# A two-layer attention and expert kernel: the last turn, product, output and store per tile of 128 tokens, and the softmax maxima moved by direct transfers

**Profile.** One profiled execution on the slowest core, in us unless ns is written; L12 is line 12 of the kernel. 1 busy time (PEld: TensorE's weight loads), 2 busy tenths in 40 slices (PEclk: granted clock), 3 DMA queues, 4 the chain that ended last, 5 costly groups with the idle time before them and its releaser, 6 DMA issues.

```text
span 151.2 us, 3396 instructions; the slowest of 8 cores (147.9 to 151.2 us)
## 1 busy us (share of the span) xinstructions
PE 142.8 (94%) x1222; PEld 116.6 (77%) x1222; DVE 113.7 (75%) x306; ACT 110.5 (73%) x222; POOL 78.9 (52%) x100
## 2 busy tenths in 40 slices
PE   6799979999999999999999999698999999999993
PEld 4488877898998998979666855374556989998882
DVE  2579757875798689978686676743788899999983
ACT  3157638274998396657989999299999979698650
POOL 8800999524699427999980520003900359357600
PEclk9999999999999999999999999999999999999999
DMA  5995133878000000000000000000000000000002
GB/s 93 117 357 213 42 83 88 224 263 275 9 0 0 4 0 2 5 9 7 0 0 4 0 0 13 11 2 4 0 4 0 0 0 4 0 0 2 4 0 69
DMA packets 3954, 7.22 MB, mean 48 GB/s; under 512 B 609, under 2 KB 2146, under 8 KB 3810
## 3 DMA queue, kind: packets, MB, share of 16 engines
q1 hardware_dynamic: 3522, 6.75, 16.0%
q10 hardware_dynamic: 416, 0.26, 0.6%
HBM read 5.11 MB, written 0.33 MB: 36 GB/s over the span
## 4 chain that ended last, share of the span: by engine, by line
PE 71%; ACT 7%; DMA 6%; DVE 4%; POOL 4%; issue 3%; SPq 2%; DVEq 0%; ACTq 0%; POOLq 0%
PE ps L506 15%; PE ps L572 6%; PE ps L483 6%; ACT probs L749 5%; PE ps L636 5%; PE ps L522 5%; PE ps L484 4%; PE ps L487 4%; PE ps L619 4%; PE ps L563 3%; PE ps L389 2%; DMA qk_st<-squares 2%; DMA scr_m<-mpt 2%; DMA qk_st<-scr_m 2%; PE ps L494 2%
## 5 line engine op out<-in xcount | busy, mean ns | idle before, releaser
L1035 DVE TENSOR_REDUCE smax<-ps 128x2 f32<-128x1024 f32 x32 | 38.3, 1222 | 15.3 <-PE ps L522 15.3
L749 ACT ACTIVATE probs<-ps 128x1024 f32<-128x1024 f32 x32 | 30.9, 1036 | 3.3 <-PE ps L563 3.0
L506 PE MATMUL ps<-w_sb,hid 128*128 128x128 f32 x256 | 31.6, 278 | 0.0
L506 PEld LDWEIGHTS ps<-w_sb,hid 128*128 128x128 f32 x256 | 29.7, 192 | 1.1 <-issue 0.7
L709 ACT ACTIVATE hid<-ps 128x512 f32<-128x512 f32 x32 | 18.7, 604 | 10.4 <-PE ps L487 9.6
L720 ACT ACTIVATE part_y<-ps,cw 128x128 f32<-128x128 f32 x64 | 18.2, 376 | 7.1 <-PE ps L506 4.2
L483 PE MATMUL ps<-x_hi,w_hi 128*128 128x256 f32 x64 | 20.1, 315 | 0.0
L878 POOL TENSOR_TENSOR z<-z,part_y 128x256 f32<-128x256 f32 x16 | 11.7, 732 | 14.3 <-ACT part_y L720 10.3
L484 PE MATMUL ps<-x_hi,w_lo 128*128 128x256 f32 x64 | 17.9, 279 | 0.0
L487 PE MATMUL ps<-x_lo,w_hi 128*128 128x256 f32 x64 | 17.9, 279 | 0.0
L572 PE MATMUL ps<-probs,v_aug 128*32 128x256 f32 x256 | 16.7, 384 | 0.0
(11 more groups left out here) (224 smaller groups left out, 296.7 us busy)
## 6 DMA issues: line engine op xcount, KB each, us to landing
c_second<-in_second SPq DMA_DIRECT2D x1, 1028.0 KB
w_sb<-in_w SPq DMA_DIRECT2D x1, 768.0 KB, 10.2
probs<-in_w SPq DMA_DIRECT2D x1, 512.0 KB, 8.8
qk_st<-scan SPq DMA_DIRECT2D x4, 128.0 KB, 3.0
qk_st<-scan SPq DMA_DIRECT2D x8, 64.0 KB, 2.4
qk_st<-squares SPq DMA_DIRECT2D x8, 64.0 KB, 2.7
probs<-in_v SPq DMA_DIRECT2D x1, 512.0 KB, 4.6
v_sb<-in_v SPq DMA_DIRECT2D x1, 512.0 KB, 6.7
```

Of the source, the lines that this page charges most:

```text
L506: i = e.matmul(bank[:, at_:at_ + P], slot[:, m * HS + t * P:m * HS + (t + 1) * P], w2_sb[:, 2 * (c % E0) + m, :], start=m == 0, stop=m == 1)
L749: a(probs[:, v % PROBS].rearrange("p (u c) n -> p u (c n)", u=2), pair_of("s", v), ACT.Exp, scale=float(HD) ** -0.5).then_inc(w.p_ok, 1)
L1035: e.tensor_reduce(smax[:, t, at_:at_ + HJ + 1:HJ], pair_of("unit", n), AX.X, ALU.max).then_inc(w.max_ok, 1)
```

**Old kernel.**

| | before |
|---|---|
| device time, median of 3 (lowest to highest) | 152.47 us (152.12 to 153.68) |
| the profiled execution's own time | 152.99 us |
| span in its profile, slowest core (all cores) | 151.2 us (147.9 to 151.2) |
| busy: PE, PEld, DVE, ACT, POOL | 142.8, 116.6, 113.7, 110.5, 78.9 us |
| chain that ended last: PE, ACT, DMA, DVE, POOL | 71%, 7%, 6%, 4%, 4% |
| granted TensorE clock | full in all 40 slices |

**Reference program.**

```python
x = L0_attn_q                                   # (8, 512, 128)
xn = layernorm(x)
s = L0_attn(xn)                                 # 16 heads of 8, softmax over 512 keys
g = silu(L0_ffn(xn))                            # 8 experts of 256, two loops, routed
x = x + s * g
xn = layernorm(x)
s = L1_attn(xn)                                 # below
g = silu(L1_ffn(xn))                            # 8 experts of 128, top 2, relu squared
x = x + s * g

def L1_attn(x):
    magnitude = sigmoid(x @ W_mag.T + b_mag) * 5.0
    weighted = magnitude * x
    mem_r, mem_i = cumsum(weighted * cos_phi), cumsum(weighted * sin_phi)
    acc_mag = cumsum(magnitude)
    # read out with the phase phi + x @ W_q.T + b_q, scaled by 1 / sqrt(acc_mag)
    context = concat([x * cos_phi, x * sin_phi, retrieved_r, retrieved_i])
    h = gelu(layernorm(context) * ln_g + ln_b @ W1.T + b1)
    return x + h @ W2.T + b2
```

**Change tried.** The maxima go from `mpt` straight into the query stack in four transfers per half (one for each of the four stacked groups `j`), without the DRAM tensor `scr_m`; the rows of `smax` and `mp` are laid out to match, `neg` takes two operations instead of three, and a score step waits only for the two transfers that it reads. `gT` and `mlpa` hold two PSUM banks each, one for a tile of 128 tokens; the transposition, its copy, the product, the output and the store are done and signalled per tile. The order lists of all engines and many bank numbers are new: of them the parts behind step `s.12` are shown.

```diff
-PAIRED = ("unit", "s", "hida")
+PAIRED = ("unit", "s", "hida", "gT", "mlpa")
...
 PE_ORDER = """
...
     s.12@0 mpt.1@4 pv.8@7 pv.9 s.13@3 s.14@5 pv.10 pv.11 cols@1 s.15@3 pv.12@0 pv.13 pv.14 pv.15 s.16@2 s.17@4 s.18@6
-    att.0@0 s.19@4 s.20@1 s.21@6 pv.16@3 pv.17 pv.18 pv.19 s.22@4 s.23@0 yT.0@7 pv.20@3 lg1.0@5 mag.0@4 s.24@6 s.25@0
-    pv.21 pv.22 s.26@4 s.27@6 pv.23 pv.24@2 s.28@0 s.29@3 pv.25 pv.26 pv.27 s.30@0 q.0@5 s.31@3 pv.28@7 pv.29 pv.30
-    pv.31 att.1@5 f.0.0@6 f.0.1@1 f.0.2@3 warm.6@5 tick.4@4 y2.0.0@0 yT.1@3 f.0.3@2 mag.1@1 lg1.1@3 q.1@2 y2.0.1@4
-    y2.0.2@1 f.1.0@5 hida.0@3 f.1.1@2 hidb.0 f.1.2@0 st.0@7 hida.1@5 f.1.3@0 y2.0.3@7 y2.1.0@2 y2.1.1@4 y2.1.2@3
-    hidb.1 st.1@4 gT.0@2 mlpa.0@7 mlp.0 y2.1.3@3 gT.1@5 mlpa.1@6 mlp.1 warm.7@3 tick.5@7
+    att.0@0 s.19@4 s.20@2 pv.16@1 pv.17 s.21@4 s.22@6 pv.18 pv.19 pv.20@0 yT.0@3 s.23@4 s.24@6 lg1.0@2 q.0@1 s.25@2
+    s.26@4 pv.21 pv.22 pv.23 f.0.0@1 mag.0@0 s.27@6 s.28@3 pv.24@2 s.29@0 pv.25 pv.26 s.30@3 s.31@6 pv.27 pv.28@3
+    pv.29 pv.30 pv.31 att.1@4 f.0.1@7 tick.4@3 f.0.2@3 tick.5@2 y2.0.0@0 f.0.3@5 warm.6@1 yT.1@7 y2.0.1@4 q.1@0
+    lg1.1@1 mag.1@7 f.1.0@6 hida.0@2 f.1.1@5 f.1.2@7 y2.0.2@4 hidb.0 f.1.3@1 y2.0.3@0 y2.1.0@4 y2.1.1@5 st.0@1
+    hida.1@6 hidb.1 st.1@4 y2.1.2@1 y2.1.3@0 gT.0@2 mlpa.0@4 mlp.0 gT.1@6 mlpa.1@2 mlp.1 warm.7@0
 """
...
 ACT_ORDER = """
...
-    exp.21 exp.22 yT.0 exp.23 tg.0 exp.24 exp.25 exp.26 exp.27 exp.28 exp.29 exp.30 exp.31 sqrt.0 turns.0 relu.0.0
-    square.0.0 relu.0.1 relu.0.2 square.0.1 yT.1 relu.0.3 tg.1 square.0.2 part.0.0 part.0.1 square.0.3 squares.0
-    relu.1.0 square.1.0 relu.1.1 turns.1 relu.1.2 sqrt.1 square.1.1 gelu.0 square.1.2 part.1.0 part.1.1 squares.1
-    relu.1.3 gT.0 square.1.3 mix.0 gelu.1 gT.1 mix.1
...
+    exp.19 exp.20 exp.21 exp.22 yT.0 exp.23 exp.24 exp.25 exp.26 relu.0.0 tg.0 exp.27 exp.28 exp.29 exp.30 exp.31
+    sqrt.0 turns.0 relu.0.1 square.0.0 square.0.1 relu.0.2 part.0.0 square.0.2 yT.1 part.0.1 relu.0.3 tg.1 square.0.3
+    relu.1.0 turns.1 square.1.0 sqrt.1 relu.1.1 relu.1.2 square.1.1 square.1.2 squares.0 relu.1.3 part.1.0 square.1.3
+    squares.1 part.1.1 mix.0 gelu.0 gT.0 gelu.1 gT.1 mix.1
 """
...
 DVE_ORDER = """
...
-    max.24 max.25 max.26 max.27 max.28 o.0 gate.0 max.29 max.30 max.31 neg.1 o.1 mpt.1 norm.0 gate.1 o.2 norm.1 w1g
-    o.3 norm.2 norm.3 x1.0 o.4 yn.0 sg.0 norm.4 acc.0 split.0 wc.0 o.5 rank.0 o.6 norm.5 norm.6 phase.0 residue.0 o.7
-    norm.7 cw2.0 x1.1 scan.0 yn.1 rot_a.0 recip.0 sg.1 split.1 phase.1 rot_b.0 mem.0 residue.1 wc.1 scan.1 rank.1
-    acc.1 cw2.1 var.0 rot_a.1 rot_b.1 ga.0 recip.1 mem.1 last.0.2 last.0.3 var.1 last.1.2 ga.1 mix.0 last.1.3 out.0
+    max.24 max.25 max.26 max.27 max.28 o.0 max.29 max.30 max.31 neg.1 o.1 mpt.1 norm.0 gate.0 gate.1 o.2 norm.1 w1g
+    o.3 norm.2 norm.3 x1.0 yn.0 o.4 sg.0 norm.4 split.0 phase.0 o.5 norm.5 rank.0 residue.0 wc.0 acc.0 o.6 scan.0
+    norm.6 o.7 norm.7 cw2.0 x1.1 recip.0 yn.1 rot_a.0 split.1 sg.1 phase.1 rot_b.0 wc.1 mem.0 residue.1 scan.1 acc.1
+    last.0.2 rot_a.1 rank.1 cw2.1 rot_b.1 recip.1 mem.1 var.0 last.0.3 ga.0 var.1 last.1.2 mix.0 ga.1 last.1.3 out.0
     mix.1 out.1
 """
...
             for h in range(HALVES):
                 e.wait_ge(w.mpt_ok, h + 1)
-                e.dma_start(scr_m[h], mpt[:, h, :].bitcast(F32)).then_inc(m_out[h], 16)
-                e.wait_ge(m_out[h], 16)
-                src = scr_m[h].rearrange("(p g j) n -> p g j n", p=PIECES, g=RG)
-                for p in range(PIECES):
-                    e.dma_start(q_st[SPARE + 4 * p:P:32, :, span(h)].bitcast(F32), src[p]).then_inc(shifted[h], 16)
-
-            for h in range(HALVES):
-                e.wait_ge(w.out_ok, h + 1)
-                e.dma_start(out[:, span(h), :].rearrange("o (t p) d -> p (o t) d", p=P), outb[:, tspan(h), :]
-                            ).then_inc(stored, 16)
-            e.wait_ge(stored, 16 * HALVES)
+                for j in range(HJ):
+                    e.dma_start(q_st[SPARE:P:32 // PIECES, j, span(h)].bitcast(F32),
+                                mpt[RG * PIECES * j:RG * PIECES * (j + 1), h, :].bitcast(F32)).then_inc(shifted[h][j // 2], 16)
+
+            for t in range(NT):
+                e.wait_ge(w.out_ok, t + 1)
+                e.dma_start(out[:, t * P:(t + 1) * P, :].rearrange("o p d -> p (o d)"), outb[:, t, :]).then_inc(stored, 16)
+            e.wait_ge(stored, 16 * NT)
...
                 if kind == "s":
                     v, pair = at[0], pair_of(*step)
                     h, q, kt = v // TILES2, v % TILES2 // NT, v % NT
-                    if q == 0 and kt == 0:
-                        e.wait_ge(shifted[h], 16 * PIECES)
+                    if q < 2 and kt == 0:
+                        e.wait_ge(shifted[h][q], 16 * 2)
...
                 if kind == "gT":
-                    e.wait_ge(w.ge_ok, HT * (h + 1))
-                    for c in range(2):
-                        for t in tiles(h):
-                            at_ = c * HS + t % HT * P
-                            i = e.transpose(bank[:, at_:at_ + P], ga[:, t, c * P:(c + 1) * P], ident)
-                    i.then_inc(w.gT_ps, 1)
+                    pair = pair_of(*step)
+                    for t in tiles(h):
+                        e.wait_ge(w.ge_ok, t + 1)
+                        for c in range(2):
+                            i = e.transpose(pair[:, t % HT, c * P:(c + 1) * P], ga[:, t, c * P:(c + 1) * P], ident)
+                        i.then_inc(w.gT_ps, 1)
                 if kind == "mlpa":
                     e.wait_ge(second_in, 32)
                     e.wait_ge(w.yT_ok, h + 1)
-                    e.matmul(bank[:, 0:HS].rearrange("p (t d) -> p t d", t=HT), ones[0:1, :],
-                             rows_sb[:, G1:G1 + D].unsqueeze(1).to_broadcast([1, HT, D]), start=True, stop=False)
-                    for t in tiles(h):
-                        e.matmul(bank[:, t % HT * P:(t % HT + 1) * P], yT[:, t * P:(t + 1) * P], ident,
-                                 start=False, stop=False)
+                    pair = pair_of(*step)
+                    for t in tiles(h):
+                        e.matmul(pair[:, t % HT, 0:D], ones[0:1, :], rows_sb[:, G1:G1 + D], start=True, stop=False)
+                    for t in tiles(h):
+                        e.matmul(pair[:, t % HT, 0:D], yT[:, t * P:(t + 1) * P], ident, start=False, stop=False)
                 if kind == "mlp":
-                    bank = bank_of("mlpa", h)
-                    e.wait_ge(w.gT_ok, h + 1)
-                    for t in tiles(h):
+                    pair = pair_of("mlpa", h)
+                    for t in tiles(h):
+                        e.wait_ge(w.gT_ok, t + 1)
                         for c in range(2):
-                            i = e.matmul(bank[:, t % HT * P:(t % HT + 1) * P], gT[:, c, t * P:(t + 1) * P], w2m[:, c, :],
-                                         start=False, stop=c == 1 and t == tiles(h)[-1])
-                    i.then_inc(w.mlp_ps, 1)
+                            i = e.matmul(pair[:, t % HT, 0:D], gT[:, c, t * P:(t + 1) * P], w2m[:, c, :],
+                                         start=False, stop=c == 1)
+                        i.then_inc(w.mlp_ps, 1)
...
                 if kind == "gT":
-                    e.wait_ge(w.gT_ps, h + 1)
-                    e.copy(gT[:, :, span(h)], bank_of("gT", h).rearrange("p (c n) -> p c n", c=2)).then_inc(w.gT_ok, 1)
+                    for t in tiles(h):
+                        e.wait_ge(w.gT_ps, t + 1)
+                        e.copy(gT[:, :, t * P:(t + 1) * P],
+                               pair_of("gT", h)[:, t % HT, 0:2 * P].rearrange("p (c n) -> p c n", c=2)).then_inc(w.gT_ok, 1)
 
         @block.gpsimd
         def _(e):
@@ -1031,17 +1027,16 @@
                     n = at[0]
                     e.wait_ge(w.s1_ps, n + 1)
                     a, t, j = n % 2, n // ROUND_UNITS * HT + n // 2 % HT, n % ROUND_UNITS // 4
-                    at_ = 2 * HJ * a + j
-                    e.tensor_reduce(smax[:, t, at_:at_ + HJ + 1:HJ], pair_of("unit", n), AX.X, ALU.max
+                    at_ = RG * j + 2 * a
+                    e.tensor_reduce(smax[:, t, at_:at_ + 2], pair_of("unit", n), AX.X, ALU.max
                                     ).then_inc(w.max_ok, 1)
                 if kind == "neg":
                     h, = at
                     e.wait_ge(w.max_ok, ROUND_UNITS * (h + 1))
-                    m2 = mp[:, tspan(h), :]
-                    link(ts(mneg[:, tspan(h), :], smax[:, tspan(h), :], -1.0, None, ALU.mult))
-                    link(e.tensor_copy(m2[:, :, 0:H], mneg[:, tspan(h), :]))
-                    tt(m2[:, :, H:2 * H], mneg[:, tspan(h), :], m2[:, :, 0:H].bitcast(F32), ALU.subtract
-                       ).then_inc(w.mp_ok, 1)
+                    m2 = mp[:, tspan(h), :].rearrange("p t (x q) -> p t q x", q=PIECES)
+                    m1 = smax[:, tspan(h), :]
+                    link(ts(m2[:, :, 0], m1, -1.0, None, ALU.mult))
```

(52 more changed lines are left out.)

**Estimate beforehand.** TensorE was taken to set the pace for most of what lies between the second half's maxima and the end. Terms -1.7 - 0.2 - 0.3 + 0.1 = -2.1 us gave 150.4 us, range 148.8 to 152.3 us.

**Effect.** New time over old: 1.0171, so slower.

| | before | changed |
|---|---|---|
| device time, median (lowest to highest), 4 runs each | 152.31 us (152.12 to 153.68) | 155.16 us (154.67 to 155.87) |
| ratio of the times, 95% interval | | 1.0171 (1.0093 to 1.025) |
| spans of the 8 cores in the profiled execution | 147.9 to 151.2 us | 149.2 to 154.1 us |

A forecast was written before the change was run, and what follows sets the result against it.

The forecast's parts named there:

- shorter exchange of maxima: Second half's maxima: direct transfers remove the wait before its first score product, giving back TensorE idle time, 1.7 us less.
- shorter tail: After the last product: 0.2 us off the last tile's two operations, 0.3 us off a store of half the size.
- filler product: One filler product now stands inside the list rather than at its end, 0.1 us more.
- the first one: Opening claim: the change acts only at the second half's maxima and the end; TensorE paces most of what lies between.
- The way to the other side: Between both halves' transpositions, y2.1.3 no longer fills; TensorE waits about 3.5 us: 153.9 us. Slower by over 1%: 0.08.

**Why the prediction was wrong.**

The forecast was 150.4 us, from a shorter exchange of maxima (-1.7 us), a shorter tail (-0.5 us) and a filler product (+0.1 us). Measured: 155.16 us, 1.7% above the kernel before.

**The step that failed** is the first one, that the change acts at two places, the maxima of the second half and the end. The new order lists of the first 60 us were put at nothing, without a reason, and they cost the whole loss: with two edits of them undone and all else of the change kept, the kernel takes 152.42 us, 2.7 us less, a ratio of 1.0003 (0.9962 to 1.0044) to the kernel before. A second term was too large: the exchange, taken at 1.7 us, was worth 0.1 to 0.4 us.

**The main cause.** The two edits are these. One is the place of ScalarE's copy of the weights v1 (expert weights of layer 1), which was moved ahead of four steps, to where its load has not landed. Alone in the kernel before, it made the time 2.25% longer (1.0157 to 1.0293); in the changed kernel with the old start it is worth 2.0% (1.0204 against 1.0003, intervals apart). The other is the start of TensorE's and VectorE's lists with its bank numbers: 1.3% with the copy back in its place (1.013 against 1.0003, intervals that just touch; with one of the banks put back as well it is 1.0121 against 1.0003, intervals apart). They do not add up to 3.3%: together they cost 1.7%, and with either one alone undone the kernel stays slow, 154.13 us without the early copy and 156.32 us with the old start. Part of the reason can be seen. With the copy late, the new start brings the first transposition of the maxima 1.1 us later in the mean (59.81 against 58.71 us), 0.5 us of it by the second `cut`, ScalarE's copy behind which the stacking transfers start, and 0.6 us between there and the v1 copy. With the copy early, the transposition hangs on the landing of the load, and those 0.6 us are spent inside the wait for it. That this is all of it was not shown: the landing itself came 19.4, 19.5 and 20.2 us behind the second `cut` in the means of the three kernels with the copy early.

**How the wait reaches the end.** The v1 copy before (core 3), its start 21.5 us behind the second `cut`:

```profile
38.11 1.08 ACT L725 CAST v_hi<-probs 128x1024 fp32r<-128x1024 f32 x1
```

and in the changed kernel on core 5, core 7 and core 0, where it starts 19.0, 18.4 and 21.1 us behind that step:

```profile
38.82 1.05 ACT L719 CAST v_hi<-probs 128x1024 fp32r<-128x1024 f32 x1 [3.14 <-DMA probs<-in_v]
...
33.93 1.05 ACT L719 CAST v_hi<-probs 128x1024 fp32r<-128x1024 f32 x1 [2.71 <-DMA probs<-in_v]
...
36.90 1.05 ACT L719 CAST v_hi<-probs 128x1024 fp32r<-128x1024 f32 x1 [4.76 <-DMA probs<-in_v]
```

Two things act against each other. The copy itself runs up to 3 us earlier than before, as soon as the load is there; before, it came 21.0 to 21.9 us behind the `cut`, when the load had landed on every core. But what stands behind it takes longer: from the start of the copy to the first transposition of the maxima every core of the kernel before took 21.2 us, and in the changed kernel seven of eight took 24.5 us. Those 3.2 us are about the time of four steps of ScalarE (from 39.78 us to 42.8 us on core 5), which used to be done by then and now stand behind the load. So the cost is set by the landing. In the kernel before with the copy early, the transposition came 42.84 us behind the second `cut` on the core where the load landed first (18.3 us behind it), no later than before (42.2 to 43.2 us), 45.36 us behind it on a core where the load landed at 20.8 us, and 46.74 us on another one like that where the clock fell as well. The chain in the changed kernel shows why the load is late (start us, us, what):

```profile
33.37 0.58 SPq L360
33.99 0.58 SPq L360
34.61 4.19 DMA probs<-in_v
```

The load waits its turn in the issuing engine's queue behind twenty stacking transfers of queries and keys, about 0.58 us of issue for most, and lands 4.19 us behind the start of its own issue. The Trainium skill, "DMA: Bandwidth & Descriptors", section "Anatomy of one DMA — SWDGE (gpsimd) path", puts it so that the transfer engines themselves wait for no semaphore and any such wait is held by the issuing sequencer before dispatch. This trace agrees: the issues wait for the second `cut` and begin 0.10 us behind it, and the load, which needs no `cut`, is held up with them.

**Why the slowest core lost most.** The load lands 18.4 to 21.1 us behind the second `cut`, depending on the core, and the time is that of the slowest core. With the copy early in the kernel before, the cores' mean span rose by 1.8 us and the slowest core's by 3.2 us (149.5 to 151.3 and 150.7 to 153.9 us). On some cores the clock adds to it. Stretches of 2 us on core 0 of the changed kernel (busy PE, PEld, DVE, ACT, POOL; then clock, DMA share, GB/s), behind a wait of TensorE of 1.84 us that ended at 39.04 us:

```profile
38.00:40.00 2.00, 0.96 (x8) 0.96 (x9) 0.45 (x1) 2.00 (x8) 0.86 (x2) 1.00 0.01 4
40.00:42.00 2.00, 2.00 (x12) 2.00 (x11) 1.37 (x5) 1.48 (x4) 1.28 (x3) 0.51 0.00 0
42.00:44.00 2.00, 2.00 (x13) 1.93 (x11) 0.28 (x1) 1.36 (x5) 2.00 (x2) 0.64 0.00 0
44.00:46.00 2.00, 2.00 (x20) 1.70 (x18) 1.40 (x2) 1.99 (x6) 1.92 (x3) 1.00 0.00 0
```

The granted clock went to half, 1.2 of 2.4 GHz, and this core took 25.88 us from the copy to the transposition, 1.4 us more than the seven others. The Trainium skill, "TensorE: Matmul & The Clock Gate", section "HAM oscillation — how this bites in real kernels", describes a wait for data after which the next products start at the low clock. The rows agree in part: the low clock follows the wait, but the products right behind it still start 0.11 to 0.12 us apart, and 0.21 us apart only from 40.1 us on, 1 us behind the end of the wait. The very slowest core of this execution, core 5, shows no low clock here and an early landing. It is slowest because its second `cut` came at 19.83 us, 3 us behind most others; its products before that ran at half the pace of later ones.

**The exchange of maxima (-1.7 us)** was mis-sized. The forecast read a wait of 2.98 us of ScalarE and 1.37 us of TensorE on the slowest core, and took TensorE's idle time as what could be given back. Those rows were one core's. On the eight cores of the kernel before, the path from the transposition to the first exponential of the second half took 6.79 to 8.23 us, 7.11 us in the mean, and 6.8 us of it is the floor that TensorE's own products ahead set. With the direct transfers alone the kernel took 152.20 us, a ratio of 0.998 (0.9945 to 1.0015), and 0.36 us less in the mean span. The path did get shorter; seven of eight cores had hidden all but 0.5 us of the old one already.

**The tail (-0.5 us): right.** From the last product to the end of the span the cores took 2.82 us instead of 3.28 us, -0.46 us. Both parts hold: the operations behind the last product took 0.84 us instead of 0.98 us (-0.2 was forecast), and from their end to the end of the span it was 1.98 us instead of 2.30 us (-0.3 was forecast). The filler product (+0.1 us) was not measured alone.

**What took those gains back.** In the changed kernel the exponentials of the second half take 0.24 us longer and the path from there to the last product 0.71 us. On that path TensorE is idle for 1.20 us in the mean of the cores instead of 0.33 us. Nearly all of it is one wait of its products from the read-out for VectorE (core 5, near the end):

```profile
141.37 2.00 PE L630 MATMUL ps<-w1g,work 128*128 128x257 f32 x8 [1.09 <-DVE work L1195]
```

The kernel before shows no such wait, and VectorE's share of the chain that ended last is 13% against 4%. So -0.41 us (exchange) and -0.46 us (tail) stand against +0.24 and +0.71 us: about nothing, as the ratio of 1.0003 with both early edits undone says. Which list edit of layer 1 costs the 0.71 us was not tried alone. The router's ranking and a reciprocal of 1.75 us stand ahead of the product's input, but they do so in the list before as well, so they alone do not explain it.

**The way to the other side** named beforehand was a wait of TensorE for gelu and copies behind the missing filler product, at 153.9 us. It did not come: from the first half's last product to the second half's transposition the chain runs on TensorE without a gap (core 5):

```profile
147.76 0.89 PE ps L654 x8
148.66 0.44 PE ps L639 x4
```

The time did end on the slow side, for a reason that was not named.

**What to carry to other kernels.**

In an in-order queue the place of a step that waits for a load matters more than its length. A copy of 1.05 us was moved ahead of four steps that others need, to where its load had not landed. That put 3.2 us of work behind the landing, and cost from nothing, on a core where the load landed first, to 4 us, where it landed late and the clock fell as well. So ask of each moved step whether its input has landed there, on the core where it lands last. A wait read on the slowest core is worth what it exceeds the other cores' path by, not its length. And when a diff rewrites whole order lists, compare each list word by word, first of all for steps that wait on transfers, before summing what the named parts gain.

**What the runs showed of the hardware.**

Behind a wait of TensorE of 1.84 us the granted clock of core 0 read 0.51 and 0.64 in two stretches of 2 us, so it was at 1.2 GHz for most of them, and this cost 1.4 us; on core 2 of the same execution a wait of 1.66 us in the same place was followed by the full clock. On core 5 TensorE's products started 0.21 us apart until 16.4 us and 0.12 us apart behind that, with the granted clock given as 1.00 throughout. The landing of one and the same load, counted from the same step, differed by up to 2.7 us between the cores of one execution. Four direct transfers within the chip's SBUF took 2.43 us to issue, more than the three transfers of the route through DRAM, which took 0.33 us (one) and 1.06 us (two).
